# A recommendation tower on one core: GpSimd waits once before the first gathers of tile 4

## The diff under test

GpSimd waits, before the first gather of tile 4 of part 0, until `rows_transposed` has the count of the transposes of tiles 0 and 1 of the first 256 samples. The gathers stand in one fixed order on GpSimd, so all that come behind this one wait as well. `TURN_OF[0, 0, 0]` is 1, since the made tiles have number 0, so the wait is for a count of 2.

```diff
             def gather(c, q, t, e, s):
                 first = e == 0 and s == blocks_of(c, q)[0]
+                if first and (c, q, t) == (0, 0, FT):
+
+                    pool.wait_ge(rows_transposed, TURN_OF[0, 0, 0] + 1)
                 if first and (c, q, t) == (0, 1, 0):
                     pool.wait_ge(rest_loaded, 16)
```

## What the kernel has to compute

```python
e = jnp.stack([tbl_0[ids[:, 0]], ..., tbl_39[ids[:, 39]]], axis=1)   # 2048 x 40 x 64
i_idx, j_idx = np.triu_indices(40, k=1)
vi, vj = e[:, i_idx, :], e[:, j_idx, :]
viW = jnp.einsum('bpd,pde->bpe', vi, W)                              # W: 780 x 64 x 64
z = jnp.einsum('bpe,bpe->bp', viW, vj)
h = jnp.concatenate([z, dense_ctx], axis=1)
h = jnp.maximum(h @ W_top1 + b_top1, 0.0)
h = jnp.maximum(h @ W_top2 + b_top2, 0.0)
y = h @ W_top3
```

## The kernel as it stood

| | |
|---|---|
| time, median of 3 runs | 1161.45 us (1157.18 to 1162.71) |
| time of the profiled execution | 1159.55 us |
| its span | 1157.8 us |
| TensorE busy | 1114.9 us (96%) |
| VectorE busy | 960.2 us (83%) |
| ScalarE busy | 861.1 us (74%) |
| GpSimd busy | 739.9 us (64%) |
| chain that ended last | TensorE 76%, ScalarE 14%, GpSimd 3%, issue 3%, VectorE 3%, DMA 1% |

### Its profile

One profiled execution on the slowest core, in us unless ns is written; L12 is line 12 of the kernel. 1 busy time (PEld: TensorE's weight loads), 2 busy tenths in 40 slices (PEclk: granted clock), 3 DMA queues, 4 the chain that ended last, 5 costly groups with the idle time before them and its releaser, 6 DMA issues.

```text
span 1157.8 us, 49596 instructions
## 1 busy us (share of the span) xinstructions
PE 1114.9 (96%) x19860; PEld 478.1 (41%) x19860; DVE 960.2 (83%) x841; ACT 861.1 (74%) x6608; POOL 739.9 (64%) x891
## 2 busy tenths in 40 slices
PE   8799679999989999999999999999999999999999
PEld 4256236433443333333356333333355333333333
DVE  5898588999966689999989668999986968999970
ACT  2878998575586678999977546699984755699981
POOL 7777556777764556888888555888887646432210
PEclk9899799999999999999999999999999999999999
DMA  6454334333332332333332223223322323222000
GB/s 183 142 148 113 84 96 126 93 84 75 80 69 63 88 94 68 88 77 73 76 81 74 76 72 91 77 70 79 88 70 56 83 81 90 63 57 67 21 3 18
DMA packets 58209, 93.62 MB, mean 81 GB/s; under 512 B 16757, under 2 KB 16773, under 8 KB 57978
## 3 DMA queue, kind: packets, MB, share of 16 engines
q1 hardware_dynamic: 33140, 60.10, 17.4%
q0 software_dynamic: 20224, 20.75, 10.0%
q10 hardware_dynamic: 4614, 9.61, 2.6%
HBM read 90.39 MB, written 0.01 MB: 78 GB/s over the span
## 4 chain that ended last, share of the span: by engine, by line
PE 76%; ACT 14%; POOL 3%; issue 3%; DVE 3%; DMA 1%; DVEq 0%; ACTq 0%
PE u L1250 30%; PE u L1236 17%; PE zacc L1264 15%; ACT row_prod L994 13%; PE u L1306 7%; PE u L1179 3%; POOL gathered L880 3%; PE u L1323 2%; DVE prod L1134 2%; DVE row_prod L1103 1%; PE u L1294 1%; ACT emb L948 1%; POOL first_fields L880 1%; DMA gathered<-tbl,index 1%; PE u L1282 0%
## 5 line engine op out<-in xcount | busy, mean ns | idle before, releaser
L994 ACT ACTIVATE row_prod<-row_prod 128x64 f32<-128x64 f32 x3248 | 776.5, 245 | 50.1 <-DVE row_prod L1103 49.4
L1134 DVE TENSOR_TENSOR prod<-u,emb 128x1024 f32<-128x1024 f32 x496 | 588.1, 1217 | 80.7 <-PE u L1250 79.1
L880 POOL DMA_INDIRECT gathered<-tbl,index x512 | 486.3, 950 | 233.5 <-issue 105.8
L994 ACT ACTIVATION_READ_ACCUMULATOR row_prod<-row_prod 128x1 f32 x3248 | 620.7, 191 | 0.0
L1250 PE MATMUL u<-emb,weights 64*32 64x512 f32 (+1 forms) x8816 | 518.8, 544 | 11.0 <-ACT emb L948 4.4
L1236 PE MATMUL u<-row_weights,emb 64*32 64x512 f32 (+5 forms) x5632 | 334.5, 522 | 16.8 <-DVE row_prod L1103 10.1
L1103 DVE TENSOR_TENSOR row_prod<-u,first_fields 128x1024 f32<-128x1024 f32 x203 | 247.1, 1217 | 63.2 <-PE u L1236 44.2
L1250 PEld LDWEIGHTS u<-emb,weights 64*32 64x32 f32 x8816 | 180.6, 107 | 253.6 <-issue 129.8
L1264 PE MATMUL zacc<-prod,band 64*32 64x512 f32 (+1 forms) x4480 | 276.3, 542 | 0.5 <-DVE prod L1134 0.5
L902 POOL TENSOR_TENSOR row_prod_p<-row_prod_p 128x512 f32<-128x512 f32 (+4 forms) x210 | 129.3, 616 | 97.0 <-DVE row_prod_p L1103 91.0
L1236 PEld LDWEIGHTS u<-row_weights,emb 64*32 64x32 f32 x5632 | 112.1, 107 | 166.7 <-issue 58.9
(11 more groups left out here) (41 smaller groups left out, 180.7 us busy)
## 6 DMA issues: line engine op xcount, KB each, us to landing
weights<-w_pairs SPq DMA_DIRECT2D x140, 256.0 KB
row_weights<-w_rows SPq DMA_DIRECT2D x86, 256.0 KB
gathered<-tbl,index POOLq DMA_INDIRECT x512
w12s<-w_top ACTq DMA_DIRECT2D x8, 832.0 KB
w12s<-w_top ACTq DMA_DIRECT2D x4, 512.0 KB
first_fields<-tbl,index POOLq DMA_INDIRECT x120
h<-tbl SPq DMA_DIRECT2D x2, 224.0 KB
h<-tbl ACTq DMA_DIRECT2D x2, 224.0 KB
```

Of the source, the lines that this page charges most:

```text
L880: pool.indirect_dma_start(out=to, out_offset=None, in_=tables[2 * t + e], in_offset=bass.IndirectOffsetOnAxis(ap=index[:, col:col + 1].bit ...
L994: last = nc.scalar.activation(x, x, ACT.Copy, accum_out=row_sums[:, c % 2, s, q:q + 1])
L1134: nc.vector.tensor_tensor(result, products, x, ALU.mult).then_inc(prod_ready, 1)
```

## Timing with the edit

The edit cost 0.53% of the run time.

| | before | after |
|---|---|---|
| time, median | 1161.23 us (10 runs, 1157.18 to 1162.82) | 1166.37 us (10 runs, 1164.91 to 1169.94) |
| ratio to before | | 1.0053, 95% interval 1.0038 to 1.0068 |
| span of the profiled execution | 1157.8 us | 1168.2 us |
| TensorE busy | 1114.9 us | 1122.9 us |
| VectorE busy | 960.2 us | 960.6 us |

The kernel is slower by 1161.23 x 0.0053 = 6.2 us, with 4.4 to 7.9 us from the interval (the medians alone are 5.1 us apart).

The account below looks back on a forecast made before the run. GpSimd's gather stream, one each 1.25 us, was taken to bound the kernel's start (13 to 42 us). Sum: 1161.45 + 6.1 = 1167.5 us, range 1164.3 to 1170.5; slower by over 0.5% 0.54.

Parts of the forecast that it names:

- The hold opens at 19.1, and the stream behind it is 6.1 us late: At the first gather of tile 4, GpSimd waits until about 19.1 instead of 13.04; every later gather moves by 6.1 us.
- Nothing is saved ahead of the hold: Before 19 us the hold could spare only traffic; the transpose of tiles 0 and 1 had no DMA wait to shorten.
- Tile 7 is transposed near 41.5; a faster landing might give one us back: At tile 7, transpose near 41.5 instead of 35.40 us; faster landing of its rows might return one microsecond.
- Tiles 4 and 5 are late too, but that idle time lies in front of the same wait: At tiles 4 and 5, rows arrive late, but the idle time precedes the same wait; no separate cost was added.
- Behind tile 7 all work moves with it: After tile 7, VectorE, idle 3.51 us, starts work that moves with it; weight loads move along; 6.1 us stays.
- From 60 us TensorE is busy for 19.55 of 20 us: From 60 us, TensorE is busy 19.55 of 20 us, so a delay isn't made good later.
- The way to end not slower: Tiles 7 to 11: 1.0 us sooner landing, 1.86 us wait gone, 1.7 us slack; 1163 us; within 0.5% given 0.43.
- The clock might cost another microsecond: Behind the 3.20 us wait for tile 7, the already low clock might add another microsecond.

## Review

### Why the prediction was right, and which step of it missed

I had forecast 1167.5 us, 6.1 us more than before; the kernel took 1166.37 us, a ratio of 1.0053 (1.0038 to 1.0068), or 6.2 us.

The main cause is the lateness of GpSimd's gather stream, which TensorE was already waiting for. GpSimd issues one gather each 1.25 us without a pause. The added wait (the hold) opened at 19.41 us where the first gather of tile 4 had gone out at 13.04, 6.37 us late, and tile 11, which needs the 32nd gather from there, was transposed at 65.28 instead of 58.51, 6.77 us late. When the hold was lengthened so that the stream started 11.2 us late, tile 11 was 12.3 us late and the kernel took 12.3 us more (7.7 to 17.0).

Point by point:

- *The hold opens at 19.1, and the stream behind it is 6.1 us late.* Right, 0.3 us short: 19.41 and 6.37 to 6.41.
- *Nothing is saved ahead of the hold, as the transposes of tiles 0 and 1 wait for no DMA.* Right: they started at 18.48 instead of 18.28.
- *Tile 7 is transposed near 41.5; a faster landing might give one us back.* Right: 41.32. Its last gather took 3.1 us from issue to use instead of 3.6, so half a us came back.
- *Tiles 4 and 5 are late too, but that idle time lies in front of the same wait.* Right in what it costs: with TensorE made to wait 2.94 us for tile 4 and the gathers left alone, the kernel took 1160.18 us against 1159.76, a ratio of 0.9999 (0.9983 to 1.0015). Tile 4 was 2.45 us late there, and 3.76 in the changed kernel.
- *Behind tile 7 all work moves with it, so its lateness goes on to the end.* This step missed. It holds as far as tile 11: VectorE was 5.42 us late behind tile 7 and 5.78 at its last step ahead of tile 11. But tile 7 isn't the last gate, the last place where the pace waits for gathered rows. At tile 11, 16 gathers further, TensorE waits 1.86 us for rows in the kernel before and VectorE is idle for 1.30 us, and that can absorb lateness. With the two weight loads that slow tile 11's rows moved away, VectorE's lateness fell there from 5.70 to 4.31 us. In the changed kernel tile 11 was late itself and raised it to 7.58, of which 0.85 is a lower clock. The gate that passes the lateness on is therefore tile 11, and since the stream was as late there as at tile 7, the sum came out all the same.
- *From 60 us TensorE is busy for 19.55 of 20 us, so a delay isn't made good later.* No delay was made good, but not for that reason alone: the figure reached only to 80 us. From 120 to 160 us TensorE of the kernel before is busy for only 26.60 of 40 us; there ScalarE is busy for all 40.00 and carries the delay, and its copies of the tiles start 8.3 us late from 88 to 173 us.
- *The way to end not slower: tile 7 lands 1.0 us sooner, the wait before tile 11 goes, and slack between them takes up 1.7 us.* It didn't come. Tile 7 landed 0.5 us sooner, and the wait grew from 1.86 to 2.86 us. ScalarE issues two 832 KB weight loads behind the copy of tile 9, which had moved along by 5.7 us, so they met tile 11's gathers again: the last one took 65.28 - 58.20 = 7.1 us from issue to use, and 6.8 us before (58.51 - 51.74). With those loads moved behind tile 15 the wait was gone and the ratio to the kernel before was 1.0031 (1.0013 to 1.0049), which still overlaps 1.0053; the kernel before with its loads moved wasn't run. The loads, which I had not followed, thus kept up a wait that would have had to go for this rival. Nor did slack between tiles 7 and 11 take anything up, as the 5.42 and 5.78 us show.
- *The clock might cost another microsecond.* Not behind tile 7, where it was low in both kernels: the 32 matmuls there took 3.67 us before and 3.56 after. With filler matmuls in the waits they took 1.95 us, and the kernels with and without the hold still stood 7.7 us apart (1168.66 and 1160.94 us). Behind tile 11 it did: at a granted clock of 0.50 from 66 to 69 us the changed kernel lost 1.6 us more. In the same pair of profiles the kernel before lost 1.7 us at 0.51 from 174.5 to 178 us, where the changed one ran at 1.00.

So the mechanism was right, and the closeness of 6.1 and 6.2 is in part luck. The forecast's path, tile 7 alone, left 4.3 us on VectorE once tile 11 no longer waited; tile 11 made it 6.8 us on TensorE; and the clock steps of 1.6 and 1.7 us that follow cancel in this pair of profiles.

The Trainium skill, DMA: Bandwidth & Descriptors, section "Issuing engines are not separate DMA queues", says that transfers started by ScalarE, SyncE and GpSimd run on the same 16 DMA engines and interleave; the 7.1 us of tile 11's last gather, beside the 2.5 us of tile 6's (35.69 - 33.18), and the vanished wait with the loads moved agree with it. From 60 to 65 us the DMA engines were busy all the time in the changed kernel, at 396 GB/s, and 0.53 of it at 128 GB/s with the loads moved.

What stays open: in the profiled pair the difference is 10.4 us, of which 3.1 arise near 350 us, where TensorE is busy in both and the granted clock is 0.50 for 5 us after and 1.00 before. Profiles with a hold show it and don't: the longest hold has none. Why it falls there isn't shown. How many of the ten executions behind each median hold such steps isn't known either, so how much of the measured 6.2 us is clock stays open.

### What to carry to other kernels

An in-order stream of issues has one lateness. In these runs a wait put into it cost about that lateness less the smallest room in front of any later consumer, as long as the stream hadn't caught up; look for all consumers that wait on it, not only the next, and for the last of them above all. A hold of 6.1 us placed 60 us later, where the first pair of tiles had 10.5 us from its last gather to its transpose, cost 3.8 us (1.5 to 6.2): the fourth pair had only 5.9, and the trace shows three waits, 4.2 us in sum, at the second to fourth pairs. Before a producer is held back, check that somebody waits for what the hold is to spare (here DMA traffic before the first transposes).

### What the runs showed of the hardware

- An indirect gather of 128 rows of 256 bytes costs GpSimd 0.94 to 0.95 us plus 0.30 to 0.31 us before the next (the first of a run took 1.1 to 1.2 us). The DMA engines' busy share made no difference: it was 1.00 from 60 to 65 us in the changed kernel, and the gathers kept their pace. The landing does depend on the traffic: 2.5 us from issue to use at tile 6; at tile 11, 6.0 to 7.8 us in the six profiles in which TensorE waits for its rows with 1.6 MB of weight loads in flight, and at most 4.2 us (61.89 - 57.69) with those loads moved.
- TensorE's clock moves between its two levels at places that the work alone doesn't fix. The same 5.2 us stretch ran at a granted clock of 1.00 in one profile and 0.50 in another, and moved everything behind it by 3.1 us, half of the effect that was to be measured. One pair of profiles therefore can't be subtracted from end to end; the lateness has to be followed step by step, and the medians decide.
